# First attention's output product on four banks, its first norm on ScalarE, and bank copies in another element order

**Profile.** How to read it: one execution, slowest core, us unless ns; L and a number is a source line. 1 busy time by engine, 2 the same in 40 slices (tenths; PEclk the granted TensorE clock), 3 DMA queues, 4 the chain that set the end, 5 groups by cost and what they waited for, 6 DMA issues and landing times.

```text
span 502.4 us, 9534 instructions
## 1 busy us (share of the span) xinstructions
PE 444.3 (88%) x3774; PEld 393.1 (78%) x3774; DVE 323.9 (64%) x798; ACT 191.4 (38%) x372; POOL 163.1 (32%) x181
## 2 busy tenths in 40 slices
PE   3979999999776689999999878999799998999991
PEld 1759999999655479978888767866688987999990
DVE  3996696673314279756988837637179968576542
ACT  2712312201466784002766612448155243333310
POOL 0023303220723435903555404203032037243710
PEclk9999998999888799999999958999589999999996
DMA  8970300000040000696555560348000040000002
GB/s 333 427 307 1 90 1 1 1 18 0 0 142 0 0 3 1 159 263 152 97 106 93 84 212 26 119 144 151 8 1 2 1 137 3 0 19 29 20 31 47
DMA packets 58566, 40.56 MB, mean 81 GB/s; under 512 B 30586, under 2 KB 56058, under 8 KB 58010
## 3 DMA queue, kind: packets, MB, share of 16 engines
q1 hardware_dynamic: 52714, 33.79, 24.4%
q10 hardware_dynamic: 5552, 5.67, 3.4%
q0 software_dynamic: 256, 0.49, 0.4%
HBM read 26.87 MB, written 13.07 MB: 79 GB/s over the span
## 4 chain that ended last, share of the span: by engine, by line
PE 67%; DVE 12%; ACT 10%; DMA 6%; issue 3%; POOL 1%; SPq 1%; POOLq 0%; DVEq 0%; ACTq 0%
PE bank L562 16%; PE bank L1013 7%; PE bank L997 5%; ACT arena_x L1576 4%; PE bank L703 4%; PE bank L651 3%; PE bank L1002 3%; PE bank L756 3%; PE bank L814 3%; PE bank L776 2%; DMA arena_nn<-c_scratch 2%; PE bank L871 2%; PE bank L728 2%; PE bank L786 2%; PE bank L920 2%
## 5 line engine op out<-in xcount | busy, mean ns | idle before, releaser
L562 PE MATMUL bank<-arena_qk,arena_x 128*128 128x193 f32 x528 | 92.4, 334 | 4.0 <-DVE arena_x L1079 3.6
L562 PEld LDWEIGHTS bank<-arena_qk,arena_x 128*128 128x128 f32 x528 | 89.2, 195 | 5.9 <-issue 5.9
L1815 POOL TENSOR_TENSOR arena_nn<-arena_nn,st 72x432 f32<-72x432 f32 x32 | 29.1, 909 | 44.4 <-DVE st L1279 44.4
L651 PE MATMUL bank<-arena_ht,arena_x 128*128 128x192 f32 x96 | 25.8, 418 | 15.8 <-ACT arena_x L1576 7.4
L1013 PE MATMUL bank<-arena_qk,arena_x 128*128 128x192 f32 x216 | 38.6, 330 | 0.0
L1661 ACT ACTIVATE arena_nn<-arena_nn 72x432 f32<-72x432 f32 x32 | 18.0, 564 | 50.9 <-POOL arena_nn L1815 50.9
L1013 PEld LDWEIGHTS bank<-arena_qk,arena_x 128*128 128x128 f32 x216 | 34.9, 189 | 2.2 <-issue 2.2
L651 PEld LDWEIGHTS bank<-arena_ht,arena_x 128*128 128x128 f32 x96 | 20.4, 244 | 20.8 <-issue 20.7
L1740 ACT ACTIVATE arena_x<-bank,bf1s 128x384 f32<-128x384 f32 x36 | 18.3, 578 | 37.6 <-PE bank L1002 37.6
L1760 POOL TENSOR_TENSOR arena_qk<-arena_nn 128x512 f32<-128x512 f32 x6 | 8.0, 1334 | 69.0 <-DVE arena_nn L1087 69.0
L1199 DVE TENSOR_SCALAR arena_x<-bank,colqs 64x192 f32<-64x192 f32 x12 | 6.7, 561 | 35.7 <-PE bank L657 35.5
(11 more groups left out here) (230 smaller groups left out, 1013.7 us busy)
## 6 DMA issues: line engine op xcount, KB each, us to landing
arena_x<-in_x SPq DMA_DIRECT2D x3, 1536.0 KB, 19.6
arena_nn<-c_scratch SPq DMA_DIRECT2D x16, 243.0 KB
c_scratch<-arena_x SPq DMA_DIRECT2D x12, 216.0 KB, 4.3
arena_x<-in_x ACTq DMA_DIRECT2D x3, 768.0 KB, 7.5
arena_ht<-in_wtok SPq DMA_DIRECT2D x4, 576.0 KB, 11.2
arena_x<-in_x SPq DMA_DIRECT2D x1, 2304.0 KB, 29.1
chosen_scratch<-swb SPq DMA_DIRECT2D x2, 864.0 KB, 4.8
v_scratch<-arena_x ACTq DMA_DIRECT2D x6, 288.0 KB, 3.8
```

What stands on the lines that cost most here:

```text
L562: mm = pe.matmul(bank[:, b, c0:c0 + D + 1], xs[:, slot(r), c, u, :], vw[:, a, u, c, :], start=(first and c == 0), stop=(last and c == CH - 1))
L651: pe.matmul(bank[:, 2 * (u % 3) + h, 0:HC], wqk[:, which, h, m * P:(m + 1) * P], ht[:, h, t0:t0 + HC], start=True, stop=False)
L1815: pool.tensor_tensor(sv, sv, mx[0:2 * T, n % NR, :].unsqueeze(2).to_broadcast([2 * T, H, T]), ALU.subtract).then_inc(s_sub, 1)
```

**Starting point.**

- median of three runs: 506.2 us (505.58 to 507.23)
- the profiled execution: 504.28 us, span 502.4 us
- granted TensorE clock, mean: 0.941
- PE busy: 444.3 us (88%)
- VectorE (DVE) busy: 323.9 us (64%)
- ScalarE (ACT) busy: 191.4 us (38%)
- GpSimd (POOL) busy: 163.1 us (32%)

**Computes.**

```python
h = _L0_tok_ref(x, ...)                       # (64, 36, 192)
q, k, v = (shape_heads(h @ W + b) for ...)    # 12 heads of 16
scores = q.k + q.pos_k[i-j] + pos_q[i-j].k    # / sqrt(48)
h = _layernorm(h + softmax(scores) @ v @ Wo + bo)
...
normed = _ln(hidden_states, g1, b1)           # of the second block
scores = sigmoid(normed @ Wr + br)            # chooses 15% of the tokens
kk, v = normed @ Wk + bk, normed @ Wv + bv
```

**Patch.** The copies of the query, key and position banks take the same elements in another order: the innermost dimension is now the one that is contiguous in the destination. The output product uses four banks for the first nine tiles, two after. The normed tiles are written by ScalarE (`n_norm`) with a scale and a shift; VectorE only makes the shifts, still one row behind `resid`. ScalarE's order per row becomes norm of row i, turned row i - 1, value copies of row i - 2. The first scores wait for 14 of 18 value tiles.

```diff
-            return blocks[64 * r:64 * r + 64, r::2, GRID * i:GRID * i + GRID].rearrange("p b (s j) -> p s j b", s=2)
+            return blocks[64 * r:64 * r + 64, r::2, GRID * i:GRID * i + GRID].rearrange("p b (s j) -> p b s j", s=2)
...
-            return bank[64 * h:64 * h + 64, 2 * (u % 3):2 * (u % 3) + 2, 0:HC].rearrange("p s (j b r) -> p s j b r", j=TPR, r=2)[:, :, :, :, r]
+            return bank[64 * h:64 * h + 64, 2 * (u % 3):2 * (u % 3) + 2, 0:HC].rearrange("p s (j b r) -> p r b s j", j=TPR, r=2)[:, r, :, :, :]
...
-            pe.wait_ge(vz_ready, NT)
+            pe.wait_ge(vz_ready, VG[-2])
...
+                if n == 0:
+                    pe.wait_ge(vz_ready, NT)
...
+            def wo_bank(n):
+
+                return n % 4 if n < 3 * TPR else n % 2
+
             def wo(i):
                 for n in range(TPR * i, TPR * i + TPR):
-                    if n >= 2:
-                        pe.wait_ge(r_ready, n - 1)
+                    last = [k for k in range(n) if wo_bank(k) == wo_bank(n)]
+                    if last:
+                        pe.wait_ge(r_ready, last[-1] + 1)
                     for m in range(2):
-                        mm = pe.matmul(bank[:, n % 2, 0:D], ...
+                        mm = pe.matmul(bank[:, wo_bank(n), 0:D], ...
...
                     if i == 3:
                         pe.wait_ge(s_wf, 64)
+                        pe.wait_ge(r_ready, 3 * TPR)
...
-                    dve.tensor_copy(cA.rearrange("p i (h j) -> p j h i", h=4)[:, j0:j0 + 3, :, :],
-                                    bank[:, u % 6, 0:3 * GC].rearrange("p (j h i) -> p j h i", j=3, i=T)).then_inc(p2c_dve, 1)
+                    dve.tensor_copy(cA.rearrange("p i (h j) -> p h i j", h=4)[:, :, :, j0:j0 + 3],
+                                    bank[:, u % 6, 0:3 * GC].rearrange("p (j h i) -> p h i j", j=3, i=T)).then_inc(p2c_dve, 1)
...
-            def n_norm(i):
+            def shifts(i):
                 dve.wait_ge(ln_rstd, i + 1)
-                for n in range(TPR * i, TPR * i + TPR):
-                    centre(0, norm[:, n, :], nat[:, n, :], n, 3).then_inc(n_ready, 1)
-                dve.scalar_tensor_tensor(nb1[:, TPR * i:TPR * i + TPR], lnv(0, i, 0), -1.0, lnv(0, i, 2), ALU.mult,
-                                         ALU.mult).then_inc(nb_ready, 1)
+                dve.scalar_tensor_tensor(nb1[:, TPR * i:TPR * i + TPR, :], lnv(0, i, 0).unsqueeze(2).to_broadcast([P, TPR, 2]), -1.0,
+                                         lnb[:, 0, TPR * i:TPR * i + TPR, 2:4], ALU.mult, ALU.mult).then_inc(nb_ready, 1)
...
                 if i:
-                    n_norm(i - 1)
+                    shifts(i - 1)
...
-            turned(0, n_ps, nt_ready, 4, "g1", "b1")
-            for i in range(GRID):
-                if i + 1 < GRID:
-                    turned(i + 1, n_ps, nt_ready, 4 + 2 * ((i + 1) % 2), "g1", "b1")
+            def n_norm(i):
+                act.wait_ge(nb_ready, i + 1)
                 for n in range(TPR * i, TPR * i + TPR):
-                    act.wait_ge(v2_ps, n + 1)
-                    act.copy(v2s[:, n, :], bank[:, 2 + n % 2, 0:D + 1]).then_inc(v2_ready, 1)
+                    act.activation(norm[:, n, :], nat[:, n, :], ACT.Identity, scale=lnb[:, 0, n, 3:4],
+                                   bias=nb1[:, n, 1:2]).then_inc(n_ready, 1)
+
+            for i in range(GRID + 2):
+                if i < GRID:
+                    n_norm(i)
+                if 1 <= i <= GRID:
+                    turned(i - 1, n_ps, nt_ready, 4 + 2 * ((i - 1) % 2), "g1", "b1")
+                if i >= 2:
+                    for n in range(TPR * (i - 2), TPR * (i - 1)):
+                        act.wait_ge(v2_ps, n + 1)
+                        act.copy(v2s[:, n, :], bank[:, 2 + n % 2, 0:D + 1]).then_inc(v2_ready, 1)
```

More of the change, by code:

```diff
@@ L222, in build @@
         lnb = sb("lnb", [P, 3, NT, 4])
-        nb1 = sb("nb1", [P, NT])
+        nb1 = sb("nb1", [P, NT, 2])
         wsum = sb("wsum", [P, 1])
@@ L807, in _ @@
             pe.wait_ge(s_wat, 64)
+            def wo_bank(n):
+                return n % 4 if n < 3 * TPR else n % 2
             def wo(i):
                 for n in range(TPR * i, TPR * i + TPR):
-                    if n >= 2:
-                        pe.wait_ge(r_ready, n - 1)
+                    last = [k for k in range(n) if wo_bank(k) == wo_bank(n)]
+                    if last:
+                        pe.wait_ge(r_ready, last[-1] + 1)
                     for m in range(2):
-                        mm = pe.matmul(bank[:, n % 2, 0:D], ot[:, m, 2 * n:2 * n + 2, :].rearrange("p t b -> p (t b)"),
+                        mm = pe.matmul(bank[:, wo_bank(n), 0:D], ot[:, m, 2 * n:2 * n + 2, :].rearrange("p t b -> p (t b)"),
                                        wos[:, m, :], start=(m == 0), stop=(m == 1))
@@ L1227, in _ @@
                     j0 = GRID * s + 3 * x
-                    dve.tensor_copy(cA.rearrange("p i (h j) -> p j h i", h=4)[:, j0:j0 + 3, :, :],
-                                    bank[:, u % 6, 0:3 * GC].rearrange("p (j h i) -> p j h i", j=3, i=T)).then_inc(p2c_dve, 1)
+                    dve.tensor_copy(cA.rearrange("p i (h j) -> p h i j", h=4)[:, :, :, j0:j0 + 3],
+                                    bank[:, u % 6, 0:3 * GC].rearrange("p (j h i) -> p h i j", j=3, i=T)).then_inc(p2c_dve, 1)
                 else:
                     j0 = GRID * s
-                    dve.tensor_copy(cB.rearrange("p i (h j) -> p j h i", h=4)[:, j0:j0 + GRID, :, :],
-                                    bank[:, u % 6, 0:3 * GC].rearrange("p (j h i) -> p j h i", j=GRID, h=4)).then_inc(p2c_dve, 1)
+                    dve.tensor_copy(cB.rearrange("p i (h j) -> p h i j", h=4)[:, :, :, j0:j0 + GRID],
+                                    bank[:, u % 6, 0:3 * GC].rearrange("p (j h i) -> p h i j", j=GRID, h=4)).then_inc(p2c_dve, 1)
                 if u == 1:
@@ L1303, in resid @@
                     dve.wait_ge(hb_ready, n + 1)
-                    dve.tensor_tensor(nat[:, n, :], bank[:, n % 2, 0:D], nat[:, n, :], ALU.add).then_inc(r_ready, 1)
+                    dve.tensor_tensor(nat[:, n, :], bank[:, n % 4 if n < 3 * TPR else n % 2, 0:D], nat[:, n, :], ALU.add).then_inc(r_ready, 1)
                 dve.wait_ge(r_ready, TPR * (i + 1))
@@ L1679, in h1 @@
                 act.activation(nat[:, n, :], nat[:, n, :], ACT.Identity, scale=lnb[:, 0, n, 2:3],
-                               bias=nb1[:, n:n + 1]).then_inc(h1_ready, 1)
-            turned(0, n_ps, nt_ready, 4, "g1", "b1")
-            for i in range(GRID):
-                if i + 1 < GRID:
-                    turned(i + 1, n_ps, nt_ready, 4 + 2 * ((i + 1) % 2), "g1", "b1")
-                for n in range(TPR * i, TPR * i + TPR):
-                    act.wait_ge(v2_ps, n + 1)
-                    act.copy(v2s[:, n, :], bank[:, 2 + n % 2, 0:D + 1]).then_inc(v2_ready, 1)
+                               bias=nb1[:, n, 0:1]).then_inc(h1_ready, 1)
+            def n_norm(i):
+                act.wait_ge(nb_ready, i + 1)
+                for n in range(TPR * i, TPR * i + TPR):
+                    act.activation(norm[:, n, :], nat[:, n, :], ACT.Identity, scale=lnb[:, 0, n, 3:4],
[9 more added lines that the diff above has]
+                        act.copy(v2s[:, n, :], bank[:, 2 + n % 2, 0:D + 1]).then_inc(v2_ready, 1)
             for u in range(2 * GRID):
```

**Outcome.** Faster: a run takes 1.3% less time than it did.

The kernel now takes 499.75 us, the median of four runs (498.61 to 501.44), against 506.12 us before (505.58 to 507.23). The ratio is 0.9874, with a 95% interval of 0.9841 to 0.9907: 6.4 us or 1.3% faster. The profiled execution took 501.44 us, span 499.6 us, mean clock 0.952; it is the slowest of the four, so its span shows only 2.8 us of the gain.

The account below looks back on a forecast made before the run. Two stages were to decide: query and key, bound by TensorE alternating with ScalarE copies, and the output product, bound by a loop through ScalarE. 506.2 - 10.5 - 0.4 + 7.5 = 502.8, less about 0.8 for clock: 502.0 us, range 496.5 to 507.5.

Parts of the forecast that it names:

- The query and key copies are on the path, and their order is what makes them slow: Query and key stage: waits alternate between TensorE and ScalarE copies of 0.60 us; writing six neighbouring words shortens them.
- 44 of these copies at 0.36 us: Query and key stage: about 44 ScalarE copies on the chain each shrink by 0.24 us, taking 10.5 us off the path.
- About 0.8 us for the clock in the first stage: Query and key stage: shorter pauses give back a little of TensorE's clock, about 0.8 us gained.
- Nothing at the first scores: First scores: starting them earlier gives nothing, since that start waits for a DMA.
- 0.4 us at the position products: Position products: they keep TensorE full, so faster VectorE copies give only about 0.4 us at their end.
- The loop through ScalarE in the output stage: Output product: norms ahead of value copies make a row 8.3 us against 5.1; net stage loss some 7.5 us.
- 1.5 us from four banks at the start of that stage: Output product: four banks and freed VectorE bring its first rows about 1.5 us forward.
- three rows at 3.2 us less 1.5: Output product: about three rows pay 3.2 us each, against first rows 1.5 us earlier; net loss put at 7.5 us.
- the opposite case: Strided bank reads hold query copies at 0.48 us, saving 5; output rows at lower clock cost 9; about 510 us; slower 0.17.
- The sum: Whole kernel: 506.2 - 10.5 - 0.4 + 7.5 = 502.8 us, then about 0.8 us for clock, giving 502.0 us.

**Why the prediction was right in its outcome, and where its terms missed.**

The forecast was 502.0 us with a range of 496.5 to 507.5 us; measured were 499.75 us, down from 506.12. The main cause is the new element order of the query and key copies: with the new order of the query, key and position copies and nothing else changed the kernel took 490.59 us, against 502.55 for the kernel before on that chip, and its first stage 41.9 us instead of 55.2; the stretch of the position products changed by only 0.2 us. The output stage gave much of it back: with that stage alone changed the kernel took 513.00 us, and the stage 45.0 us instead of 37.1.

- **The query and key copies are on the path, and their order is what makes them slow: right.** ScalarE's copy of 192 elements fell from 601 to 424 ns. The Trainium skill, SBUF — State Buffer, section "Door 1: The DMA port swizzle", says that consecutive accesses that stay within one 16-byte line run at full bandwidth and that each step to a new line pays; the trace agrees, with the 601 and 424 ns here, and it adds that strided reads of the banks did not prevent the gain.
- **44 of these copies at 0.36 us: both numbers missed.** A copy measured 0.424 us, and the chain of waits holds 50 of them and not 44: 30.1 us before and 21.2 us after, so 9.0 us and not 10.5 left it. The 0.36 was scaled from a copy without a bias operand; these carry one per partition. In the output stage value copies of nearly the same size (193 elements), without a bias and with contiguous reads, took 317 ns; which of the two differences costs the rest was not separated. The Trainium skill, ScalarE: Activation LUTs, section "What ACT_TABLE_LOAD costs", puts an activation with such a bias operand at about 280 ns plus 0.833 ns per element; the estimate by that page is 440 ns for 192 elements, and the trace roughly agrees, with 424.
- **About 0.8 us for the clock in the first stage: too small, but by how much depends on what is compared.** The stage gained 13.2 us. From the kernel before to the changed one the copies account for 9.0 of it and TensorE's part of the chain, 21.8 to 17.5 us with the clock from 0.85 to 1.00, for about 4. But a higher clock with the old copies gave far less. With the output stage alone changed, the first stage ran at clock 0.94 and took 52.9 us: TensorE held only 17.2 us of the chain, but ScalarE's old copies 32.5. With extra small products that keep TensorE at work in its pauses it was the same (clock 0.91, 18.1 and 32.5 us, the stage 55.0). So the clock by itself, as far as it rose there, was worth 0.2 and 2.3 us, the shorter copies 9 to 11, and the rest came only with both; each of these figures rests on one trace a kernel.
- **Nothing at the first scores, 0.4 us at the position products: near for the latter, not tested alone for the former.** VectorE's last copy on the chain fell from 0.89 to 0.62 us. The earlier first scores were not tried by themselves; from the first position product to the output stage the kernels with them took 113.2 to 116.9 us and those without 113.1 to 114.7, so no trace shows a gain.
- **The loop through ScalarE in the output stage: right in mechanism, and near in size.** On ScalarE the norms of a row stand ahead of the value copies of two rows before, and the shift that they need comes only after VectorE has finished the next row. Forecast were 8.3 us a row instead of 5.1 and a net loss of 7.5 us. With the output stage alone changed the row took 7.8 us and the stage 45.0 instead of 37.1 us, 7.9 more. With the value copies put ahead of the norms, and the same norms on ScalarE, the row took 5.1 us and the stage 37.3. The cause is the order and not the load. The Trainium skill, PSUM — Partial Sum Buffer, section "Engine vs sequencer instructions", calls ScalarE's queue a strict first-in, first-out one; the trace agrees: a value copy waited behind the norms and the turned row from 306.05 to 307.88 us though its own product was done.
- **1.5 us from four banks at the start of that stage: near.** With four banks and the norms left on VectorE the stage took 35.8 us, against 37.6 with two banks; the kernels took 491.62 and 490.59 us, so the whole did not gain. The terms as given, three rows at 3.2 us less 1.5, add up to a loss of 8.1 us; the forecast put 7.5.
- **The lower clock in that stage: left out of the forecast's sum, named only in the opposite case, and it came.** In the changed kernel a row took 9.2 us in the profile and the stage lost 11.4. With TensorE kept at work in its pauses the clock rose from 0.76 to 0.95 and the stage fell to 43.0 us with the loop still in place, so by these two traces 5.5 of the 11.4 went with the clock and 5.9 with the loop. The opposite case had 9 us for the output rows; it did not turn the sign, since the copies gave more than its 5 us.
- **The sum: in part luck.** Forecast were 4.2 us, measured 6.4 at the medians and 2.8 between the two profiles. In the profiles the first stage gained 13.2 us where the forecast had 11.3, and the output stage lost 11.4 where it had 7.5: two misses of opposite sign. The remaining 3.6 us of the measured gain lie in runs without a trace, and their place is not known.

**What to carry to other kernels.**

Where banks are emptied on the path, order the copy by the destination's contiguous dimension; here that paid even at the price of reads of the bank that are 64 words apart (601 to 424 ns). Count what follows from the shorter pauses too, as TensorE's clock rose with them (0.85 to 1.00); with the old copies a clock of 0.91 and 0.94 was worth 0.2 and 2.3 us, since these copies then ended last. Before work is moved to an engine that looks idle, write down that engine's program order: work that waits for the next row must not stand ahead of the copy that frees a bank for this one. Here putting the norms behind the copies was worth 11 us of stage time (48.5 to 37.3). And change one thing at a time: the new copies alone took 490.59 us, 9.2 less than the whole change, and neither the four banks nor the moved norms made a kernel faster than that.

**What the runs showed of the hardware that was not expected.**

- The same code late in the program ran at two clocks. From 352 to 367 us of the kernel before, the clock was 0.69, then 0.50. With extra products in the query stage, 170 us earlier, the matching stretch ran at 1.00 for its first ten microseconds and at 0.66 after, and the program from the key products on took 162.6 instead of 170.1 us. Extra products in the output stage, closer by, did not do that (169.2 us). What sets it was not isolated. In all eight traces TensorE waits just before that stretch for a gather from memory, and how fast the 36 passes behind it ran goes with the gather's length: 3.20 us behind the gather of 3.67 us, 5.21 behind that of 4.07, and 5.95 in the six others, behind 5.17 to 5.69. The two short gathers come from the same chip, so the chip, the gather and the extra products are not told apart. The difference is as large as the whole effect of the change, so totals of a few runs mislead and stage lengths are to be compared.
- VectorE's copies of 128 x 432 elements depended on the length of the runs that they write: 916 ns word by word, 695 ns in runs of three words, 608 ns in runs of six. ScalarE took 526 ns for the same copy in runs of three and 535 ns in runs of six.
- A higher clock for TensorE bought almost nothing while ScalarE's copies were slow: in two kernels with the old copies TensorE's part of the chain fell from 21.8 to 17.2 and 18.1 us, and the copies' part rose from 30.1 to 32.5 us.
